# A 32-field interaction tower: which pairs of fields are computed with the batch on partitions, and the order of all work

## The edit

Fields 0 to 3 are done as duos with all fields from 4 on (before: from 12 on); fields 4 to 7 from 12 on (as before); 8 to 11 from 20 on (as before); 12 to 15 from 28 on (before: 24); 16 to 19 no longer (before: from 28 on). Items and duos are 32 and 32 in each half as before. The list of steps is written out: F fields, I item, D duo, S sum, C and Z clear and copy the sums, R rows_z, J, K, L, M the dense steps, each with half and number; a, v or p with a unit's number is a reduction on ACT, DVE or POOL. The table gives 76 units to ACT, 38 to DVE and 14 to POOL. The first duo, (1, 0), reads field pairs 0 to 3; the first one before, (3, 0), read up to pair 7. Slots are numbered by a counter.

```diff
-SUM_BATCH = 8
-
-SUM_LAG = 4
-REDUCE_LAG = 2
...
-ROWS_FROM = {0: 3, 1: 3, 2: 5, 3: 6, 4: 7}
...
+ROWS_FROM = {0: 1, 1: 3, 2: 5, 3: 7}
...
+ORDER = """
+F0.0 F0.1 I0.0 F0.2 F0.3 D0.0 F0.4 a0 I0.1 C0 D0.1 F0.5 I0.2 a2 I0.3 a3 D0.2 I0.4 F0.6 D0.3 I0.5 a5 S8 v1 v4 v6 v7
+F0.7 D0.4 a8 a9 I0.6 D0.5 I0.7 D0.6 F0.8 D0.7 I0.8 S8 a10 v13 v15 I0.9 a11 F0.9 D0.8 a12 D0.9 I0.10 I0.11 a14 I0.12
+a16 F0.10 a17 a18 D0.10 D0.11 v21 S8 I0.13 F0.11 I0.14 I0.15 I0.16 a19 a20 I0.17 D0.12 D0.13 a22 D0.14 S8 a23 D0.15
+D0.16 a24 F0.12 a26 I0.18 I0.19 F0.13 a28 I0.20 D0.17 F0.14 I0.21 I0.22 a30 v25 v27 D0.18 a31 I0.23 a32 a34 S8 D0.19
+v29 I0.24 a35 a37 v33 D0.20 F0.15 a39 D0.21 S8 I0.25 a40 I0.26 I0.27 a41 F1.0 D0.22 v36 I0.28 a42 a43 I0.29 S8 D0.23
+F1.1 D0.24 I0.30 I0.31 I1.0 a46 v38 v44 a47 D0.25 F1.2 F1.3 D0.26 a48 S8 D0.27 a50 Z0 v45 I1.1 F1.4 v49 a51 D0.28
+D0.29 C1 a52 F1.5 a54 I1.2 a55 I1.3 a56 D0.30 D0.31 v53 D1.0 S8 D1.1 F1.6 a57 I1.4 I1.5 F1.7 I1.6 I1.7 v59 a58 D1.2
+D1.3 v61 a60 a62 a63 D1.4 S8 F1.8 D1.5 I1.8 R0 v64 v67 a65 D1.6 v68 a66 v70 D1.7 K0.0 I1.9 F1.9 v72 a69 K0.1 I1.10 a71
+v73 F1.10 a74 I1.11 D1.8 v75 D1.9 a76 K0.2 I1.12 D1.10 a77 F1.11 D1.11 a78 I1.13 a81 I1.14 v79 a82 I1.15 v80 S8 F1.12
+D1.12 v83 D1.13 D1.14 a84 a85 K0.3 I1.16 D1.15 D1.16 a87 v93 F1.13 p86 p88 p91 I1.17 a89 a90 I1.18 I1.19 p97 a92 v94
+a96 S8 D1.17 p99 D1.18 D1.19 L0.0 a98 v95 D1.20 D1.21 F1.14 a101 I1.20 I1.21 a104 a105 D1.22 p100 I1.22 v103 S8 I1.23
+a107 D1.23 F1.15 I1.24 I1.25 a108 p102 p106 D1.24 a109 p111 D1.25 v110 a112 L0.1 a114 I1.26 D1.26 a116 D1.27 D1.28
+p113 M0 a117 v119 a118 v121 D1.29 I1.27 S8 D1.30 p115 D1.31 a123 v124 v127 I1.28 S8 p120 a126 p122 I1.29 I1.30 p125 R1
+I1.31 J1.0 J1.1 S8 J1.2 J1.3 Z1 K1.0 K1.1 K1.2 K1.3 L1.0 L1.1 M1
+"""
...
-    steps, who, held = [], [], []
...
+    names = {"F": "fields", "I": "item", "D": "duo", "C": "clear_z", "Z": "copy_z", "R": "rows_z",
+             "J": "dense_1_rows", "K": "dense_1", "L": "dense_2", "M": "dense_3"}
+    engines = {"v": "dve", "a": "act", "p": "pool"}
+    steps, who, summed = [], {}, 0
+    for word in ORDER.split():
+        at = [int(x) for x in word[1:].split(".")]
+        if word[0] == "S":
+            steps.append(("sum", summed, at[0]))
+            summed += at[0]
+        elif word[0] in engines:
+            steps.append(("reduce", at[0]))
+            who[at[0]] = engines[word[0]]
         else:
+            steps.append((names[word[0]], *at))
+    assert summed == 2 * ENTRIES and sorted(who) == list(range(2 * UNITS))
+    return steps, [who[u] for u in range(2 * UNITS)]
...
-    slot_at, made_at, made = {"singles": 0}, {}, 0
+    slot_at, made_at, made, used = {"singles": 0}, {}, 0, 1
...
-            slot_at[s] = len(slot_at)
+            slot_at[s] = used
+            used += 1
...
-                slot_at[s, odd] = len(slot_at)
+                slot_at[s, odd] = used + odd
+            used += 2
```

More of the change, by code:

```diff
@@ L25 @@
 GATHER_RING = 16
-SUM_BATCH = 8
-SUM_LAG = 4
-REDUCE_LAG = 2
-LAST_ITEMS = 8
 RANGES = (0, 4, 8, 16, 24, 32)
-ROWS_FROM = {0: 3, 1: 3, 2: 5, 3: 6, 4: 7}
[L38 to L50, removed]
+ROWS_FROM = {0: 1, 1: 3, 2: 5, 3: 7}
[15 more added lines that the diff above has]
+"""
 def pair(i, j):
@@ L149, in schedule @@
 def schedule():
-    steps, who, held = [], [], []
[L158 to L204, removed]
-        else:
[L206 to L270, removed]
+    names = {"F": "fields", "I": "item", "D": "duo", "C": "clear_z", "Z": "copy_z", "R": "rows_z",
+             "J": "dense_1_rows", "K": "dense_1", "L": "dense_2", "M": "dense_3"}
```

## What the kernel has to compute

```python
e = jnp.stack([tbl_f[ids[:, f]] for f in range(32)], axis=1)      # 512 x 32 x 64
p, q = e[:, ids_x, :], e[:, ids_y, :]                             # all pairs i < j
pw = jnp.einsum('bpi,pij->bpj', p, w)                             # w: 496 x 64 x 64
z = jnp.einsum('bpj,bpj->bp', pw, q)
h = jnp.concatenate([z, dense_ctx], axis=1)                       # 512 x 512
h = jnp.maximum(h @ W_top1 + b_top1, 0.0)
h = jnp.maximum(h @ W_top2 + b_top2, 0.0)
y = h @ W_top3
```

## Baseline

| | before |
|---|---|
| median time | 242.16 us |
| profiled execution, time | 241.72 us |
| profiled execution, span | 239.8 us |
| PE busy | 205.4 us (86%) |
| VectorE (DVE) busy | 181.1 us (76%) |
| ScalarE (ACT) busy | 159.3 us (66%) |
| GpSimd (POOL) busy | 143.1 us (60%) |
| mean granted TensorE clock | 0.979 |
| units reduced by ACT / DVE / POOL | 73 / 45 / 10 |

### Profiler output for the unedited kernel

The page is one execution under the profiler, slowest core; times in us unless marked ns, Lnnn a source line. Parts: engine busy times, 40 slices in busy tenths (PEclk is TensorE's granted clock), DMA queues, the critical chain, the costliest instruction groups (busy, mean ns, idle before and its releaser), DMA issues.

```text
span 239.8 us, 5389 instructions
## 1 busy us (share of the span) xinstructions
PE 205.4 (86%) x1504; PEld 133.2 (56%) x1504; DVE 181.1 (76%) x234; ACT 159.3 (66%) x1217; POOL 143.1 (60%) x193
## 2 busy tenths in 40 slices
PE   0009679699997998989899899999999999999986
PEld 0006354446755666664656557577577565755563
DVE  6002535349899999999999998899879888999210
ACT  0022000109899989999999969989989899960021
POOL 4777777777777777777777777771606457500000
PEclk9999979769999999999999999999999999999999
DMA  3899999994313311111111111110000000000000
GB/s 70 175 178 213 206 177 194 206 177 138 68 39 69 85 28 31 27 31 28 23 31 27 30 29 23 29 29 14 0 3 3 1 1 3 1 3 0 0 3 0
DMA packets 40921, 14.36 MB, mean 60 GB/s; under 512 B 37819, under 2 KB 38331, under 8 KB 40892
## 3 DMA queue, kind: packets, MB, share of 16 engines
q1 hardware_dynamic: 33916, 9.51, 21.3%
q0 software_dynamic: 4096, 4.20, 9.2%
q10 hardware_dynamic: 2880, 0.30, 1.1%
HBM read 14.00 MB, written 0.00 MB: 58 GB/s over the span
## 4 chain that ended last, share of the span: by engine, by line
PE 54%; DVE 16%; issue 12%; POOL 12%; DMA 2%; ACT 2%; DVEq 0%
PE slots L733 17%; PE slots L672 15%; POOL gathered L466 12%; PE z_ps L761 9%; DVE rows L604 5%; DVE products L581 4%; DVE row_sums L617 4%; PE slots L785 3%; PE slots L800 3%; PE slots L791 3%; PE slots L693 3%; DVE products L587 2%; ACT rows L520 2%; DMA gathered<-in_tbl,ids_sb 1%; DVE rows L611 1%
## 5 line engine op out<-in xcount | busy, mean ns | idle before, releaser
L466 POOL DMA_INDIRECT gathered<-in_tbl,ids_sb x128 | 120.9, 945 | 40.1 <-issue 35.4
L520 ACT ACTIVATE rows<-rows 128x64 f32<-128x64 f32 x584 | 139.8, 243 | 3.4 <-DVE rows L604 2.7
L520 ACT ACTIVATION_READ_ACCUMULATOR rows<-rows 128x1 f32 x584 | 110.3, 189 | 0.0
L672 PE MATMUL slots<-e_pairs,weights 64*128 64x256 f32 x448 | 66.8, 414 | 5.3 <-DVE rows L604 2.4
L733 PE MATMUL slots<-weights,e_pairs 64*128 64x256 f32 x512 | 68.8, 393 | 1.7 <-DVE products L581 0.7
L604 DVE TENSOR_TENSOR rows<-slots,gathered 128x1024 f32<-128x1024 f32 x52 | 62.5, 1216 | 2.5 <-PE slots L733 2.4
L581 DVE TENSOR_TENSOR products<-slots,e_pairs 128x1024 f32<-128x1024 f32 x43 | 51.9, 1218 | 13.6 <-PE slots L672 13.6
L733 PEld LDWEIGHTS slots<-weights,e_pairs 64*128 64x128 f32 x512 | 48.8, 188 | 15.1 <-issue 11.8
L672 PEld LDWEIGHTS slots<-e_pairs,weights 64*128 64x128 f32 x448 | 42.5, 196 | 25.6 <-issue 22.4
L587 DVE TENSOR_TENSOR products<-slots,e_pairs 128x512 f32<-128x512 f32 x42 | 26.9, 683 | 26.1 <-PE slots L672 25.9
L481 POOL TENSOR_TENSOR rows<-rows 128x256 f32<-128x256 f32 (+4 forms) x50 | 19.8, 395 | 24.5 <-DVE rows L604 20.4
(11 more groups left out here) (39 smaller groups left out, 71.9 us busy)
## 6 DMA issues: line engine op xcount, KB each, us to landing
weights<-in_L_rec_w SPq DMA_DIRECT2D x48, 128.0 KB
gathered<-in_tbl,ids_sb POOLq DMA_INDIRECT x128, 2.5
weights<-in_L_rec_w SPq DMA_DIRECT2D x10, 64.0 KB
weights<-in_L_rec_w SPq DMA_DIRECT2D x6, 96.0 KB
w_sb<-in_W_top SPq DMA_DIRECT2D x1, 512.0 KB
w_sb<-in_W_top SPq DMA_DIRECT2D x32, 2.0 KB
w_sb<-in_W_top SPq DMA_DIRECT2D x24, 4.0 KB
weights<-in_L_rec_w SPq DMA_DIRECT2D x10, 32.0 KB, 2.2
```

What stands on the lines that cost most here:

```text
L466: pool.indirect_dma_start(out=gathered[:, t, x % GATHER_RING, f, :], out_offset=None, in_=tables[2 * m + f], in_offset=bass.IndirectOffset ...
L520: last = nc.scalar.activation(of, of, ACT.Copy, accum_out=row_sums_of(u)[:, t, k:k + 1])
L672: return nc.tensor.matmul(slot(s, odd)[:, HALF * c:HALF * c + HALF], weights_of.rearrange("k p l -> k (p l)"), fields, start=True, stop=True)
```

## Expected

Bounds in turn: slow fields to about 52 us, VectorE from 68 to 140 us, PE from 140 to 220 us, then a dense tail. 242.2 - 5.0 (PE idle) + 0.7 (early waits) - 0.7 (tail) = 237.2 us, range 231.5 to 241.5.

## Measured

New time over old: 0.9413, so faster.

The changed kernel takes 228.33 us (median of 4, 227.6 to 228.48) where the kernel before took 242.37 us beside it (241.91 to 243.03): a ratio of 0.9413, 95% interval 0.9382 to 0.9444. That is 14.0 us, nearly three times the forecast 5.0, and outside the stated range. The spans are 225.8 and 239.8 us, also 14.0 us apart.

What follows compares the result with a forecast made beforehand.

Steps and rivals of the forecast that it cites:

- the forecast 5.0: Whole kernel: the time was to fall from 242.2 to 237.2 us.
- ScalarE's early start: Well before 52 us: first duo needs field pair 3 instead of 7, so idle ScalarE gets reductions; no separate size.
- The ceiling: From 68 to 140 us: VectorE's relief gives back at most PE's 6.4 us of idle time; 5.0 us taken.
- from 140 us on PE is full: From 140 to 220 us: PE is busy 79.37 of 80 us.
- The early stretch: Up to about 52 us: early waits for fields at low clock stay or grow, by an estimated 0.7 us.
- VectorE's relief: VectorE's full stretch, 68 to 140 us: it loses 9 to 11 reductions, 6 to 7.5 us.
- The tail: Kernel's end: copy of z hides under two rows-part steps behind the last sum, 0.7 us off the wait.
- The strongest counter-case: Field evictions queue behind ScalarE's reductions, PE waits, low-clock stretch grows: 245 us; slower by over 0.3% had chance 0.12.

## Afterwards

### Why the prediction was wrong

The forecast was 237.2 us (231.5 to 241.5); the kernel took 228.33 us. The side was right, the size nearly three times too small, and the new split, which was credited through ScalarE's early start, brings nothing alone.

**The main cause.** The time falls by 14.0 us because of the written-out order, in which the sequence of steps, the engine that reduces each unit and the place of each reduction fit each other; the new split of fields alone brings nothing. PE, with the same 1504 matmuls, waits 0.6 us in all from 44 us on instead of 8.7, and is busy for 5.9 us less. With the split alone the kernel took 242.41 us (ratio 1.003). With the split and the table's first ten steps it took 238.39 us, with the whole table 228.33 us. The table's steps with the old model's choice of engines took 253.2 us, and the old model's steps with the table's choice of engines (behind a common start) 268.88 us; in both the reductions also stood at partly other places. So about 4 of the 14 us belong to the first ten steps, and about 10 us to a fit of order and engines behind them.

**The ceiling was false.** The step that failed first was "can't give back more", the bound on what the relief of VectorE is worth: PE idled 6.4 us of 72 under a full VectorE, so at most 6.4 us could come back, and 5.0 were taken. But PE's busy time held waits as well. From 68 to 140 us the block matmuls took 135 ns of busy time each before (53.61 us for 396) and 127 ns after (55.45 us for 438), while the sums took 120 ns each in both (9.62 us for 80, 13.47 us for 112). Where the kernel before has its blocks back to back they start 0.87 us apart for eight; where VectorE holds the slots, as at the end, they start 1.13 us apart, and no idle time shows. PE's timeline of the kernel before:

```profile
86.29 1.03 PE L733 MATMUL slots<-weights,e_pairs 64*128 64x256 f32 x8
87.16 1.03 PE L672 MATMUL slots<-e_pairs,weights 64*128 64x256 f32 x8
88.02 1.03 PE L733 MATMUL slots<-weights,e_pairs 64*128 64x256 f32 x8
...
206.22 1.13 PE L733 MATMUL slots<-weights,e_pairs 64*128 64x256 f32 x8
207.35 1.13 PE L672 MATMUL slots<-e_pairs,weights 64*128 64x256 f32 x8
208.49 1.14 PE L733 MATMUL slots<-weights,e_pairs 64*128 64x256 f32 x8
```

In the 72 us PE got through 42 more block matmuls and 32 more of the sums' matmuls than before; at 127 and 120 ns that is 9.2 us of work, where 5.0 were forecast. The Trainium skill, "Perfetto Trace Analysis", "Identifying the Most-Contended Engine", says that matmul busy time does not tell how near PE is to its limit, as matmuls are pipelined; this trace agrees, with 135 and 127 ns of busy time for the same block matmul. For the same reason "from 140 us on PE is full", which was taken as a floor, was none: in the kernel before, VectorE and not PE leads the chain of waits from about 204 to 217 us, and the changed kernel has no such piece.

**The early stretch was booked as a loss.** The prediction read that PE ran at a clock of 0.79 (28 to 36 us) and 0.57 (44 to 52 us) in two stretches and added 0.7 us, since fields would be waited for longer. As far as the tenth item or duo this was so: the changed kernel finished it 1.6 us later (46.4 and 44.8 us), and up to about 38 us its matmuls ran at half speed, eight block matmuls in 2.08 us instead of 1.03. What was missed is the stretch behind it. From 44 to 52 us the granted clock is 1.00 instead of 0.57. The two levels are 1.2 and 2.4 GHz; a mean of 0.57 over 8 us is mostly the lower one. In the kernel before, PE had waited 1.58 us for fields just ahead of it. The order of the first steps decides this: with the split alone PE waited 3.3 us for the second half of field pair 7, and eight matmuls then took 2.08 us instead of 1.03; with the table's first steps, among them the clearing of the sums and the first sum ahead of that pair, this wait was gone, the clock from 44 to 68 us was 1.00 instead of 0.84, and the kernel took 4.0 us less.

What the fallen clock costs can be estimated from executions of one program. With seven early reductions given to VectorE the changed kernel took 233.8 us with the dip and 230.4 us in the one execution without. The kernel before took 242.2 us as a mean of 18 executions at a mean clock of 0.979, and 239.49 us in the one at 1.00. So some 2.7 of the 14 us go with the clock, and 11 us do not. The Trainium skill, "TensorE: Matmul & The Clock Gate", "What's actually happening", names the same two levels and says that the low one is the state of an idle engine; this trace agrees in that the 2.08 us follow PE's waits.

**VectorE's relief was real and worth less.** The forecast was that 9 to 11 reductions leave VectorE's full stretch; 13 left (25 before, 12 after). But given 7 back there, the kernel lost only 2.3 us (3.0 us by the traces), which makes an estimated 4.3 to 5.6 us for 13; and with 13 cut out of the kernel before, it gained only 2 us, because ScalarE, at 71.0 of 72 us, was then the full engine, and its reductions made up 53.1% of the chain of waits in that stretch instead of 5.5%. The prediction looked at VectorE alone where ScalarE, at 70.05 of 72.00 us, stood 2 us behind it.

**The early start of ScalarE is not enough.** The split alone gives it (10.2 us busy from 20 to 44 us instead of 2.3), and the kernel gains nothing. With 7 early units on VectorE instead, the changed kernel loses 5.5 us at the median, most of it with the fallen clock, and 2.1 us in the execution without: VectorE, busy in all 8.00 us from 44 to 52, cannot take them over.

**The tail came as forecast.** From the end of PE's last item to the end of the span it takes 15.8 us instead of 18.4. Of these 2.6 us, 1.85 us are a sum that now stands ahead of the last item and is only moved; the other 0.7 us are the wait for the copy of z, which is gone:

```profile
213.68 1.99 PE L688 MATMUL slots<-z_sb,w_sb 128*128 128x256 f32 x8
215.51 3.62 PE L694 MATMUL slots<-z_sb,w_sb 128*128 128x256 f32 x16
```

**The strongest counter-case.** Evictions of fields that queue behind ScalarE's reductions did not trouble the changed kernel, but that mechanism exists: the run with mismatched engines, at 268.88 us, had 21.4 us of such waits of PE.

**What stays open.** How the 10 us behind the first ten steps divide between single features of the table (how items and duos alternate, which reductions are put off beyond 140 us, 14 units instead of 10 on GpSimd, where the dense steps stand) is not shown. The table's steps with other engines, and its engines with other steps, were slower than the kernel before, each with one placing of the reductions; a better placing may exist. The worth found for VectorE's load (2 to 5.6 us) covers about half at most. Whether the table's order needs the new split at all was not tried.

### What to carry to other kernels

Where two engines are each above 95% busy in the same stretch, removing load from the fullest may give little (2 us for about 7 us here), as the next stands right behind it; read how many instructions got through in the stretch, and the spacing of equal ones, not PE's busy time. Work that needs nothing from outside (a clearing, a sum of finished products) belongs ahead of the instruction that will wait for a transfer, the more so as a wait here also brought several microseconds at half speed; the run that did this, with other early moves, took 4.0 us less. And an order and its assignment to engines are one object: a good order with another assignment was 11 us slower than the plain one, so either is to be changed only together with the other and with the places of the reductions.

### What the runs showed of the hardware that was not expected

- The same program falls into a half-speed stretch in some executions and not in others: with seven early reductions on VectorE 233.78, 233.86 and 234.44 us at a mean clock of 0.985, and 230.41 us at 1.00; the kernel before mostly 0.979 to 0.993, with 239.49 us in the one execution at 1.00.
- The granted clock in the rows did not show every slow stretch. In the changed kernel eight block matmuls at 35.71 us took 2.08 us and the same eight at 40.02 us took 1.03 us, while the rows from 28 to 36 and from 36 to 44 us both read 1.00: the clock records of this trace begin at about 38 us, and what lies before counts as full speed. The durations of equal matmuls are the surer sign.
- For the same reason two waits that look different in the rows had the same effect. Behind a wait of 2.31 us at 31.7 us in the changed kernel (row 1.00) four block matmuls took 1.23 us instead of 0.70; behind one of 2.33 us at 31.5 us in the kernel before (row 0.79) sixteen took 3.29 us instead of 2.00.
- Waits of about the same length did differ elsewhere. Behind 1.58 us at 45.6 us in the kernel before, eight block matmuls took 2.08 us; behind 1.67 us at 51.8 us, with the table's first ten steps put into the split kernel, eight took 1.13 us.
